# Key sine products on GpSimd, and new instruction orders on all engines

## The edit

The key sine product (part 1 of `sin`) moves from VectorE to GpSimd, with the same inputs and output; query products and the key cosine stay on VectorE, and TensorE's `turn_s` of the keys waits for GpSimd. The lists of all four engines are new. On GpSimd the two loads of the experts' second weights (`load_w2`) and the scaled bias (`bqs`) stand later in the list. Of the lists, the whole of GpSimd's and the lines of VectorE's that hold the `unit` beats are shown; everything behind the lists is shown whole.

```diff
...
     "DVE": """
...
-        a.momx a.xn a.hxb b.momx b.xn w.tab.0 a.red.0.0 b.hxb a.cos.0.0.0 w.tab.1 a.sin.0.0.0 a.cos.0.1.0 a.red.0.1 a.unit.0.0 a.sin.0.1.0 a.unit.0.1
-        a.cos.0.0.1 a.cos.0.1.1 a.sin.0.1.1 a.sin.0.0.1 b.red.0.0 b.fw_norm a.max.0.0.0 b.cos.0.0.0 b.unit.0.0 b.sin.0.0.0 a.max.0.1.1 b.sin.0.0.1 b.cos.0.0.1
-        a.max.0.0.1 b.red.0.1 b.cos.0.1.0 b.sin.0.1.0 a.max.0.1.0 a.scale.0.0.1 a.scale.0.0.0 a.scale.0.1.1 b.unit.0.1 b.max.0.0.1 b.cos.0.1.1 a.scale.0.1.0
-        b.res.0 b.lnm.0.1 a.x2.0.1 a.cos.1.0.0 a.red.1.0 b.product.0.0.2 b.product.0.0.0 b.product.0.0.1 b.nrm.0.1 a.sin.1.0.0 b.x2.0.0 a.unit.1.0 a.red.1.1
-        a.cos.1.1.0 a.cos.1.0.1 a.sin.1.0.1 a.sin.1.1.0 b.red.1.0 a.unit.1.1 b.product.0.1.0 b.product.0.1.2 b.product.0.1.1 a.max.1.0.0 a.cos.1.1.1
-        a.sin.1.1.1 b.x2.0.1 a.max.1.0.1 b.cos.1.0.0 a.scale.1.0.0 b.sin.1.0.0 b.unit.1.0 a.max.1.1.1 a.scale.1.0.1 b.sin.1.0.1 b.cos.1.0.1 a.max.1.1.0
-        b.red.1.1 b.cos.1.1.0 b.sin.1.1.0 a.scale.1.1.1 b.max.1.0.1 b.unit.1.1 a.scale.1.1.0 b.cos.1.1.1 b.sin.1.1.1 a.h2.1.0 b.max.1.0.0 a.lnm.1.0
...
+        a.momx a.xn a.hxb b.momx b.xn w.tab.0 b.hxb a.red.0.0 a.cos.0.0.0 a.sin.0.0.0 a.unit.0.0 a.red.0.1 a.cos.0.1.0 a.sin.0.1.0 w.tab.1 b.red.0.0
+        a.cos.0.0.1 b.fw_norm a.unit.0.1 b.sin.0.0.0 b.cos.0.0.0 a.max.0.0.0 a.cos.0.1.1 b.cos.0.1.0 a.max.0.0.1 b.unit.0.0 b.red.0.1 a.max.0.1.0 b.sin.0.1.0
+        b.cos.0.0.1 a.scale.0.0.0 a.max.0.1.1 a.scale.0.0.1 b.unit.0.1 b.max.0.0.1 b.cos.0.1.1 b.max.0.0.0 a.scale.0.1.1 a.scale.0.1.0 b.fw_unit b.max.0.1.0
+        b.product.0.0.1 b.product.0.0.0 a.x2.0.1 a.cos.1.0.0 a.red.1.0 b.x2.0.0 a.sin.1.0.0 a.unit.1.0 a.red.1.1 a.cos.1.1.0 a.sin.1.1.0 a.cos.1.0.1
+        a.unit.1.1 a.cos.1.1.1 b.product.0.1.2 b.cos.1.0.0 b.red.1.0 b.product.0.1.0 b.product.0.1.1 a.max.1.0.0 b.sin.1.0.0 b.x2.0.1 a.max.1.0.1
+        a.scale.1.0.0 b.unit.1.0 b.cos.1.0.1 b.cos.1.1.0 a.max.1.1.1 a.scale.1.0.1 b.red.1.1 a.scale.1.1.1 a.max.1.1.0 b.unit.1.1 b.sin.1.1.0 b.max.1.0.1
...
     "Pool": """
-        a.rsx b.rsx w.bqs w.band a.lnr.0.0 a.lnr.0.1 b.lnr.0.0 w.load_w2.0 b.lnr.0.1 a.lnr.1.0 w.load_w2.1 a.lnr.1.1 b.lnr.1.0 b.lnr.1.1 a.rsy.0 a.rsy.1
-        b.rsy.0 b.rsy.1 b.cm.0 a.cm.0 a.cm.1 b.cm.1
+        a.rsx b.rsx a.sin.0.0.1 w.band a.sin.0.1.1 b.sin.0.0.1 b.sin.0.1.1 a.lnr.0.0 a.lnr.0.1 b.lnr.0.0 b.lnr.0.1 a.sin.1.0.1 a.sin.1.1.1 w.bqs b.sin.1.0.1
+        b.sin.1.1.1 a.lnr.1.0 a.lnr.1.1 b.lnr.1.0 b.lnr.1.1 a.rsy.1 a.rsy.0 w.load_w2.0 b.rsy.0 b.rsy.1 b.cm.0 b.cm.1 w.load_w2.1 a.cm.1 a.cm.0
     """,
 }
...
@@ -418,6 +417,13 @@
                     j = TILES * s + a
                     pool.wait_ge(*after("DVE", s, "momy", a))
                     root(rstd[:, j:j + 1], meanvar[:, j, 1:2], 1e-5, ALU.add).then_inc(*done("Pool", s))
+                if name == "sin":
+                    pool.wait_ge(*after("DVE", W, "tab", a))
+                    pool.wait_ge(*after("DVE", s, "unit", a, t))
+                    tab = tab_sin[:, a, t, 1].rearrange("p (a n) -> p a n", a=2).unsqueeze(1).to_broadcast([P, HEADS, 2, DIM_HEAD // 2])
+                    halves = bufB[:, j, heads_of(1)].rearrange("p h (a n) -> p h a n", a=2)
+                    nc.gpsimd.tensor_tensor(bufA[:, j, heads_of(1)].rearrange("p h (a n) -> p h a n", a=2), halves[:, :, ::-1], tab, ALU.mult
+                                            ).then_inc(*done("Pool", s))
                 if name == "band":
                     pool.wait_ge(loaded["tables"], 16)
                     nc.gpsimd.tensor_copy(bandb[:].rearrange("p t n -> p (t n)"), table["band"]).then_inc(*done("Pool", s))
@@ -718,23 +724,24 @@
                     link(newton(ssq[:, j], qk_n[:, j], newt[:, j]))
                     vt(bufB[:, j, heads_of(1)], bank[:, 2 * t + 1, :].rearrange("p (h n) -> p h n", n=DIM_HEAD),
                        ssq[:, j, heads_of(1)].unsqueeze(2).to_broadcast([P, HEADS, DIM_HEAD]), ALU.mult).then_inc(*ready)
-                if name in ("cos", "sin"):
+                if name == "cos":
                     dve.wait_ge(*after("DVE", W, "tab", a))
                     if k == 0:
                         dve.wait_ge(*after("Activation", s, "sq", a, t, 0))
-                        raw_qk = bank[:, 2 * t, :].rearrange("p (h n) -> p h n", n=DIM_HEAD)
+                        source = bank[:, 2 * t, :].rearrange("p (h n) -> p h n", n=DIM_HEAD)
                     else:
                         dve.wait_ge(*after("DVE", s, "unit", a, t))
-                        raw_qk = bufB[:, j, heads_of(1)]
-                    if name == "cos":
-                        vt(bufC[:, j, heads_of(k)], raw_qk, tab_cos[:, a, t, k].unsqueeze(1).to_broadcast([P, HEADS, DIM_HEAD]), ALU.mult
-                           ).then_inc(*ready)
-                    else:
-                        dve.wait_ge(*after("DVE", s, "red", a, t))
-                        tab = tab_sin[:, a, t, k].rearrange("p (a n) -> p a n", a=2).unsqueeze(1).to_broadcast([P, HEADS, 2, DIM_HEAD // 2])
-                        halves = raw_qk.rearrange("p h (a n) -> p h a n", a=2)
-                        vt(bufA[:, j, heads_of(k)].rearrange("p h (a n) -> p h a n", a=2), halves[:, :, ::-1], tab, ALU.mult
-                           ).then_inc(*ready)
+                        source = bufB[:, j, heads_of(1)]
+                    vt(bufC[:, j, heads_of(k)], source, tab_cos[:, a, t, k].unsqueeze(1).to_broadcast([P, HEADS, DIM_HEAD]), ALU.mult
+                       ).then_inc(*ready)
+                if name == "sin":
+                    dve.wait_ge(*after("DVE", W, "tab", a))
+                    dve.wait_ge(*after("Activation", s, "sq", a, t, 0))
+                    dve.wait_ge(*after("DVE", s, "red", a, t))
+                    tab = tab_sin[:, a, t, 0].rearrange("p (a n) -> p a n", a=2).unsqueeze(1).to_broadcast([P, HEADS, 2, DIM_HEAD // 2])
+                    halves = bank[:, 2 * t, :].rearrange("p (h a n) -> p h a n", h=HEADS, a=2)
+                    vt(bufA[:, j, heads_of(0)].rearrange("p h (a n) -> p h a n", a=2), halves[:, :, ::-1], tab, ALU.mult
+                       ).then_inc(*ready)
                 if name == "max":
                     h = k
                     dve.wait_ge(*after("PE", s, "sim", a, t))
@@ -1002,7 +1009,7 @@
                             pe.wait_ge(*after("Activation", s, "v", a, t))
                         pe.wait_ge(*after("DVE", s, "cos", a, t, k))
                     else:
-                        pe.wait_ge(*after("DVE", s, "sin", a, t, k))
+                        pe.wait_ge(*after("Pool" if k else "DVE", s, "sin", a, t, k))
                     part = (bufC if name == "turn_c" else bufA)[:, j, heads_of(k)].rearrange("p a b -> p (a b)")
                     for i in range(4):
                         last = turn_onto(bank[:, 2 * t + k, i * P:(i + 1) * P], part[:, i * P:(i + 1) * P],
```

More of the change, by code:

```diff
@@ L53 @@
     "PE": """
[L54 to L73, removed]
@@ L74 @@
-        b.attend a.attend b.out.6 a.attend_out a.out.7 b.attend_out b.out.7
+        a.turn_x b.warm.0 b.warm.1 b.warm.2 b.warm.3 b.warm.4 a.qk.0.0.0 a.qk.0.0.1 b.turn_x b.warm.5 a.qk.0.1.0 b.qk.0.0.0 b.warm.6 b.warm.7 a.qk.0.1.1
+        b.fw_q b.warm.8 a.v.0.0 b.qk.0.0.1 b.warm.9 a.turn_c.0.0.0 b.warm.10 b.warm.11 a.v.0.1 b.warm.12 b.warm.13 a.turn_s.0.0.0 b.qk.0.1.0 a.turn_c.0.0.1
+        a.turn_c.0.1.0 a.turn_s.0.0.1 a.sim.0.0 b.qk.0.1.1 a.turn_s.0.1.0 b.v.0.0 a.turn_c.0.1.1 a.turn_s.0.1.1 a.sim.0.1 b.turn_c.0.0.0 b.turn_s.0.0.0
@@ new lines @@
+        b.v.0.1 b.turn_c.0.0.1 b.turn_s.0.0.1 a.turn_p.0.0.0 b.turn_c.0.1.0 b.sim.0.0 a.turn_p.0.0.1 b.turn_s.0.1.0 b.turn_c.0.1.1 b.turn_s.0.1.1 a.pv.0.0
+        a.turn_p.0.1.1 b.sim.0.1 a.turn_p.0.1.0 a.fw_turn.0 a.wo.0.0 a.pv.0.1 b.turn_p.0.0.0 b.turn_p.0.0.1 a.ln.0.0 a.wo.0.1 b.fw_turn.0 b.pv.0.0 a.fw_up.0
+        b.turn_p.0.1.0 b.wo.0.0 a.ln.0.1 b.turn_p.0.1.1 a.hn.0.0 b.ln.0.0 b.fw_up.0 a.gate.0.0.2 a.fw_down.0 b.pv.0.1 a.hn.0.1 a.gate.0.0.0 a.gate.0.0.1
+        a.gate.0.1.0 b.wo.0.1 b.hn.0.0 a.gate.0.1.1 a.gate.0.1.2 a.down.0.0.2 b.fw_down.0 a.down.0.0.0 b.ln.0.1 a.down.0.0.1 b.gate.0.0.2 b.gate.0.0.0
@@ new lines @@
+        a.down.0.1.2 b.gate.0.0.1 a.down.0.1.0 a.qk.1.0.0 a.down.0.1.1 a.qk.1.0.1 b.down.0.0.2 b.down.0.0.0 b.hn.0.1 b.down.0.0.1 a.qk.1.1.1 a.qk.1.1.0
+        b.qk.1.0.1 a.v.1.0 b.qk.1.0.0 a.turn_c.1.0.0 b.gate.0.1.0 a.turn_s.1.0.0 b.gate.0.1.2 a.v.1.1 a.turn_c.1.0.1 a.turn_s.1.0.1 b.gate.0.1.1
+        a.turn_c.1.1.0 a.turn_s.1.1.0 a.sim.1.0 b.down.0.1.2 a.turn_c.1.1.1 b.down.0.1.0 a.turn_s.1.1.1 b.down.0.1.1 b.v.1.0 b.qk.1.1.0 b.qk.1.1.1 a.sim.1.1
+        a.turn_p.1.0.0 b.turn_c.1.0.1 b.turn_c.1.0.0 b.turn_s.1.0.1 a.turn_p.1.0.1 b.turn_s.1.0.0 a.pv.1.0 a.turn_p.1.1.1 b.sim.1.0 b.v.1.1 a.wo.1.0
@@ new lines @@
+        b.turn_c.1.1.1 b.turn_s.1.1.1 b.turn_c.1.1.0 a.ln.1.0 a.turn_p.1.1.0 a.fw_turn.1 b.turn_s.1.1.0 b.turn_p.1.0.1 a.pv.1.1 a.hn.1.0 b.sim.1.1
```

(50 more changed lines are left out.)

5 lines of the change are left out of this document (added).

## The program it belongs to

```python
def rotary_xpos(q, k):
    ...
    q = q * cos * scale + rotate_half(q) * sin * scale
    k = k * cos / scale + rotate_half(k) * sin / scale
    return (q, k)

def _layer(x, wqkv, qs, ksc, wo, lg, lb, w1, b1, w2, b2):
    ...
    qkv = h @ wqkv
    q, k, v = jnp.split(qkv, 3, axis=-1)
    ...
    q = l2norm(q) * qs
    k = l2norm(k) * ksc
    q, k = rotary_xpos(q, k)
    o = local_attention(q, k, v)
    ...
```

## Baseline

| what | value |
|---|---|
| median of 3 runs | 191.66 us (191.37 to 191.71) |
| profiled execution, its own time | 191.57 us |
| its span, slowest core | 189.7 us (188.6 to 189.7 over the 8 cores) |
| TensorE busy | 177.4 us, 94% |
| VectorE busy | 159.8 us, 84% |
| ScalarE busy | 128.3 us, 68% |
| GpSimd busy | 17.9 us, 9% |
| granted TensorE clock | 1.0 in every stretch |

### Profiler output for the unedited kernel

One profiled execution on the slowest core, in us unless ns is written; L12 is line 12 of the kernel. 1 busy time (PEld: TensorE's weight loads), 2 busy tenths in 40 slices (PEclk: granted clock), 3 DMA queues, 4 the chain that ended last, 5 costly groups with the idle time before them and its releaser, 6 DMA issues.

```text
span 189.7 us, 4581 instructions; the slowest of 8 cores (188.6 to 189.7 us)
## 1 busy us (share of the span) xinstructions
PE 177.4 (94%) x1578; PEld 149.6 (79%) x1578; DVE 159.8 (84%) x515; ACT 128.3 (68%) x383; POOL 17.9 (9%) x45
## 2 busy tenths in 40 slices
...
DMA packets 5397, 12.84 MB, mean 68 GB/s; under 512 B 461, under 2 KB 3327, under 8 KB 4863
## 3 DMA queue, kind: packets, MB, share of 16 engines
...
## 4 chain that ended last, share of the span: by engine, by line
PE 56%; DVE 25%; issue 8%; DMA 4%; ACT 4%; SPq 1%; POOL 0%; DVEq 0%; ACTq 0%
PE ps L916 49%; DMA tables<-in_tables 4%; PE ps L919 3%; DVE ssq L744 3%; DVE bufA L619 3%; PE ps L923 3%; DVE qk_sum L713 2%; DVE bufC L619 2%; DVE bufB L619 2%; DVE m_w_lo L619 1%; DVE tables L619 1%; ACT bufB L524 1%; DVE hT L782 1%; ACT qkT L517 1%; DVE stats L645 1%
## 5 line engine op out<-in xcount | busy, mean ns | idle before, releaser
L578 ACT ACTIVATE qkT<-ps,small 128x256 f32<-128x256 f32 x64 | 25.7, 478 | 14.1 <-PE ps L916 14.1
L916 PE MATMUL ps<-m_w,qkT 128*128 128x128 f32 x256 | 30.9, 275 | 0.0
L524 ACT ACTIVATE bufB<-ps,ssq 128x128 f32<-128x128 f32 x64 | 28.8, 473 | 1.9 <-DVE ssq L745 1.7
L916 PEld LDWEIGHTS ps<-m_w,qkT 128*128 128x128 f32 x256 | 29.9, 192 | 0.1
L916 PE MATMUL ps<-wqkv,hT 128*128 128x512 f32 x48 | 24.8, 612 | 3.8 <-DVE bufA L619 2.4
L916 PE MATMUL ps<-x_hi,m_w_hi 128*128 128x256 f32 x64 | 19.5, 305 | 0.0
L916 PE MATMUL ps<-x_hi,m_w_lo 128*128 128x256 f32 x64 | 17.9, 280 | 0.0
L916 PE MATMUL ps<-x_lo,m_w_hi 128*128 128x256 f32 x64 | 17.9, 280 | 0.0
L916 PEld LDWEIGHTS ps<-wqkv,hT 128*128 128x128 f32 x48 | 7.5, 190 | 8.4 <-issue 4.2
L916 PE MATMUL ps<-hnT,w 128*128 128x128 f32 (+1 forms) x96 | 13.8, 280 | 0.2 <-ACT hnT L539 0.2
L524 ACT ACTIVATION_READ_ACCUMULATOR bufB<-ps,ssq 128x1 f32 x64 | 13.9, 218 | 0.0
...
## 6 DMA issues: line engine op xcount, KB each, us to landing
...
```

Of the source, the lines that this page charges most:

```text
L524: last = nc.scalar.activation(bufB[:, j, heads_of(h)].rearrange("p a b -> p (a b)")[:, i * P:(i + 1) * P], bank[:, 2 * t + h, i * P:(i + 1 ...
L578: last = nc.scalar.activation(hbuf[:, s, a % 2, 2 * t + i, :], bank[:, 1 - t, S * i:S * (i + 1)], ACT.Relu, bias=m_b1[:, a, 2 * t + i:2 * ...
L916: return nc.tensor.matmul(out, a, b, start=start, stop=stop, skip_group_check=shared)
```

## Expected

VectorE was taken to bound 15 to about 54 us and a shorter stretch near 80 to 90 us. 191.7 us less 2.3 us (2.0 first layer, 0.3 second; orders neutral) gave 189.4 us; forecast 189.5 us, range 187.6 to 191.8.

## Timing with the edit

The kernel now needs 1.1% less time.

The changed kernel takes 189.20 us (188.96 to 189.23) beside 191.58 us (191.37 to 191.71) for the kernel before in the same series: ratio 0.9886, 95% interval 0.9869 to 0.9903, so 2.2 us less, with 1.9 to 2.5 us as the interval. The forecast was 189.5 us, 187.6 to 191.8. The spans of the profiled execution are 186.6 to 187.4 us. To compare like with like, what follows is core 3 in both traces: 189.7 us before, 187.2 us after.

A forecast was written before the change was run, and what follows sets the result against it.

The forecast's parts named there:

- VectorE bounds the stretch, and its relief is the gain: VectorE bounds 15 to about 54 us, and a shorter stretch near 80 to 90 us; eight products, 5.5 us, leave it.
- The size, 2.3 us from 5.5 us of products, 2.0 in the first layer and 0.3 in the second: Of 2.7 us of key sines per layer, 2.0 us counted as gain in the first, 0.3 us in the second.
- The gain is capped by TensorE's holes, 4.3 us between 15 and 45 us: First-layer gain usable only within TensorE's holes: 1.0 us from 15 to 30 us, 3.3 us from 30 to 45 us.
- GpSimd needs 1.1 to 1.8 us for a product: Estimated GpSimd time for one key sine product, from 455 ns for a quarter of the columns; VectorE takes 686 ns.
- The key sine is ready about when it was before, so its length is hidden: GpSimd starts when unit keys are ready and runs beside the cosine, so the last key product comes about as before.
- The new orders are neutral, give or take 1 us: The new instruction orders were counted as adding nothing to the time, give or take 1 us.
- The rival: VectorE stands still while GpSimd reads its inputs, 196 us: Key cosines wait while GpSimd reads two inputs; four times on the chain adds 4.4 us, 196 us; one chance in ten.

## Looking back

### Why the prediction was right in its time, and where its steps failed

The main cause: the change makes the kernel 2.2 us faster (189.20 us against 191.58 us) because it takes eight products off VectorE, the engine through which the chain of work that ended last runs from 15 to 54 us and again in parts of the second attention layer, and the new orders hide all of the GpSimd time that replaces them. Leaving the eight products out with nothing in their place was worth 1.7 us with the old orders and 1.7 us with the new. Either half of the change alone was slower than before: the move with the old orders by 3.9 us, since there VectorE's instructions waited 4.2 us for GpSimd's and TensorE's clock fell on single cores, and the new orders with the products on VectorE by 2.7 us.

- **VectorE bounds the stretch, and its relief is the gain.** Right. The products left out altogether gave a ratio of 0.9910 (0.9894 to 0.9927).
- **The size, 2.3 us from 5.5 us of products, 2.0 in the first layer and 0.3 in the second.** The sum was near (it gives 189.4 us; 189.5 us was forecast): 1.7 us for the relief alone, 2.2 us for the change, and the intervals of the two overlap. The split was wrong, so that the sum came out so near is in part luck. With the old orders and no products, 1.1 us were won when the first sequence had finished its first layer, before any of the second layer's products, and 1.9 us of span in the end. In the kernel as changed, with the second layer's four products put back on VectorE it took 3.2 us more, with the first layer's put back as well another 1.6 us. A layer's products are worth what the orders around them make of them; the prediction read the old orders' trace and applied it to the new. That trace showed something of it: the chain of before runs through three of the first layer's four products, 2.0 us, and through 1.0 us of the second layer's, not 0.3 us.
- **The gain is capped by TensorE's holes, 4.3 us between 15 and 45 us.** That the gain is made of holes of TensorE is borne out, but they were counted in too short a stretch. Up to the last write of the first layer's output TensorE has 7.7 us of holes before (core 3, 622 instructions in 82.12 us) and 5.8 us after (624 in 80.05 us): 1.9 us of the 2.1 us of lead. Of these, 1.2 us lie before 15 us, where the prediction did not look.
- **GpSimd needs 1.1 to 1.8 us for a product.** Right: 1.28 us by itself, 1.79 us beside a VectorE instruction that also reads two inputs from the state buffer; 0.69 us on VectorE. The Trainium skill, "GPSIMD Engine Reference", section "4.1 Engine selection", gives about twice VectorE's time for operations of two inputs; the trace has 1.9 times.
- **The key sine is ready about when it was before, so its length is hidden.** Right for this change: with the products left out, the new orders gave 0.9913 (0.9897 to 0.9930) against the change's 0.9886 (0.9869 to 0.9903), no gain.
- **The new orders are neutral, give or take 1 us.** This is the step that failed. They are neutral only where the products are left out (0.9910 with the old, 0.9913 with the new). With the products on VectorE they cost 2.7 us, with the products on GpSimd they turn +3.9 us into -2.2 us. So they are not a term that can be added. The prediction's time holds since the pair was laid out together, not since the orders do nothing.
- **The rival: VectorE stands still while GpSimd reads its inputs, 196 us.** It did not happen in the change. It did in the kernel with the products moved and the orders left as they were, which took 195.3 us. There a VectorE product of 0.17 us took 0.95 us, two of 0.16 us took 0.80 us and two cosines 1.76 us instead of 0.69 us, all started inside a GpSimd sine: 4.2 us in all, near the 4.4 us that the prediction put on this way. At full clock that is the whole difference to the same kernel without the products (191.9 us against 187.8 us of span on core 3). The rest is the clock: behind the holes that this left, TensorE's clock fell to 1.2 GHz on single cores, which cost about 1.7 us there. The prediction looked at the cosines alone; the small products wait just as long. In six of eight places the new orders put VectorE work behind the unit keys that reads PSUM or a single input, and in the other two the cosine gets there first, so that GpSimd waits 0.5 us and VectorE doesn't; on VectorE 0.2 us of such waiting is left, in one small product. The Trainium skill, "SBUF — State Buffer", section "Who interferes with whom", says that VectorE with two inputs from the state buffer contends with a GpSimd instruction that reads it, that the shared port pair is an exclusive lock, and that the order of issue decides who waits; both traces agree, in both directions.
- **What the orders are worth can be seen from one kind of beat.** With only the key cosines moved, each directly behind its unit keys, the kernel took 190.89 us beside 191.08 us for the kernel before: nearly all of the gain was gone. All eight key sines took 1.79 us on GpSimd there, but TensorE waited only 0.2 us for one of them. It waited 3.5 us, where it had been 0.8 us, for query sines that now stood behind a key cosine on VectorE.
